# Moving the context exponential, the router's arithmetic and the weight splits in a fused attention and expert kernel

## The chip, the cores and the metric

The kernel runs on one core of one Trainium2 chip. The metric is the device time of one execution in microseconds, here the median of three runs. The engines are TensorE (PE, with its weight loads as PEld), VectorE (DVE), ScalarE (ACT), GpSimd (POOL) and SyncE (SP), which issues most of the DMAs.

## What is computed

The reference is a gated block with two halves, over 32 batches of 256 tokens of 256 numbers. Cut to what matters:

```python
def attention(x, context, w_qkv, w_proj, b_proj):          # 16 heads of 16
    q, k, v = split_heads(x @ w_qkv.T)
    k, v = concat([ctx_k, k]), concat([ctx_v, v])          # 77 context + 256 own keys
    p = softmax(q * 16 ** -0.5 @ k.T)
    return merge_heads(p @ v) @ w_proj.T + b_proj

def experts(x, router_gate, gate_w, up_w, down_w):         # 8 experts, 2 per token, capacity 2560
    probs = softmax(x @ router_gate)
    topw, topi = top_k(probs, 2); topw /= topw.sum(-1) + 1e-9
    ...                                                    # per expert: its best tokens, silu(x gate) * (x up) @ down

x = x + tanh(g_xattn) * attention(layernorm(x), ctx, ...)
x = x + tanh(g_ffn) * experts(layernorm(x), ...)
```

## The kernel before

The kernel has two stages, one after the other. In the first, about 1,450 us, the 32 batches go through attention, second layer norm and router, and the expert weights are scaled by 64 and split into a high and a low fp16 part on the side. In the second, about 1,250 us, tiles of 256 rows go through the experts. The change touches the first stage alone.

**The schedule of the first stage** is written out by hand. Every engine has a loop over batches, and in it 16 slots, one for each head (`body(b)` with `for h in range(H)`, from L483, L654, L717, L929, L1205 on). All engines go through the same slots in the same order, each at its own pace, held together by semaphores. `due(b, h, slot)` says which batch has a piece of work in this slot: the number of a slot counts from the batch's first head, so slot -27 is slot 5 of two batches earlier, and slot 40 is slot 8 of two batches later. Below, "slot 7" is the place in the 16.

**PE** does in a slot: `scores` (two fp16 matmuls into a bank of `pair`, 11 to 12 slots ahead, of which only DVE's row maximum is kept); `turned_scores` of the next slot's head, which is two matmuls into `self_ps` (keys on the partitions, 512 columns) and one into `ctx_ps` (the 77 context keys); in slots 0 to 2, 4 to 6, 8 to 10 and 12 to 14 a third of the product with the values (`o_ps`); and one step of the projections through the one PSUM tile `misc`, by the table `USES` (L33): x in slot 4, q in 8, k in 11, v in 2, the row maxima in 9, 13, 1 and 5, the turning back of the output (`back0`, `back1`) in 12 and 3, o in 6, the output projection in 10, the second norm's row in 0, the router in 7, the count of expert positions in 15. `self_ps` and `ctx_ps` have one buffer each: PE writes the next head's scores when ACT's exponential has read this one's (`wait(pe, self_exp, g)` L843, `wait(pe, ctx_exp, g)` L847).

**ACT** in a slot (L717 to L771): first the exponential of `self_ps` (L724), then whatever copy the slot has out of `misc` or `o_ps` (`take`, L711, which waits until PE's step of the slot before has filled it; L752 for `oTs`), the router's exponential (slot 9, L758), the fp16 copy of a weight piece (slots 7, 8 and 13, L761), and at the slot's end the exponential of `ctx_ps` (L771):

```python
act.wait_ge(self_scored, g + 1)                         # L722
act.activation(p[:, s % 8, 0:2]..., self_ps[:], ACT.Exp).then_inc(self_exp, 1)
...                                                     # copies out of PSUM, router, weights
act.wait_ge(ctx_scored, g + 1)                          # L770
act.activation(p[0:NC, s % 8, 2], ctx_ps[0:NC, 0:N], ACT.Exp).then_inc(ctx_exp, 1)
```

**DVE** has four quarters in a slot (`between`, L1167): the row maximum of the `pair` bank (L1086) comes after quarter 0, and the other pieces hang on a slot and a quarter. Those are: first norm (statistics L1071, L1077, the epsilon L1079, the row L1176), the division by the softmax's sum (`o_evac`, L1088), the residual (L1185), the second norm (L1195), and the router (`route`, L1103, in the order of the table `ROUTE`, L1163). The router finds the two best experts by comparing all pairs of the eight: greater, equal and earlier, added, summed to a rank (L1118 to L1125). A `link.wait()` makes DVE wait for its own earlier pieces.

**POOL** (L654 to L679) takes the inverse root of the two norms (L658, L661, slots 1 and 12), splits x, q, k, the context keys and o into fp16 parts (`split`, L605: a copy, then a subtraction), scales the weight pieces (L648, slots 0, 2, 3), subtracts their fp16 copies (L652, slots 10, 12, 14), and scatters the rows to DRAM (L602, slots 3, 5, 7, 9).

**SP** issues the other DMAs of the first stage in the slots of L483 to L509, each behind its own semaphore. A batch's three weight pieces are loaded at slot -6 (L503) and stored at slot 16 (L507).

Of the kernel before, what the change touches and what calls it, by code (L numbers as in the profile page):

```python
# [4 lines left out]
F32, F16, BF16, I32, U16 = mybir.dt.float32, mybir.dt.float16, mybir.dt.bfloat16, mybir.dt.int32, mybir.dt.uint16  # L5
ALU = mybir.AluOpType
# [31 lines left out]
W_SCALE, W_HIGH, W_LOW = (0, 2, 3), (7, 8, 13), (10, 12, 14)  # L38
SCATTER = (51, 53, 55, 57)

# [63 lines left out]
def flamingo_block(nc, x, ctx_kT, ctx, g_xattn, g_ffn, wqkvT, wprojT, b_proj, router_w, gate_w, up_w, down_w, out):  # L104
# [7 lines left out]
    with ctx_stack:  # L112
# [22 lines left out]
        before = sb("before", [128, 8, 8])  # L135
        slot_num = sb("slot_num", [128, 2])
        tok_of = sb("tok_of", [128, 2])
# [27 lines left out]
        lg = sb("lg", [128, 2, 8])  # L165
# [3 lines left out]
        gt = sb("gt", [128, 2, 8, 8])  # L169
        eq = sb("eq", [128, 2, 8, 8])  # L170
        rank = sb("rank", [128, 2, 8])
        oh = sb("oh", [128, 2, 2, 8])
        ohp = sb("ohp", [128, 2, 2, 8])
        pg = sb("pg", [128, 2, 2])
# [7 lines left out]
        ohs = sb("ohs", [128, 2, 8])  # L182
        ohe = sb("ohe", [128, 2, 8])
# [112 lines left out]
        ve1_ready, rs1_ready, ve2_ready, rs2_ready = sem("ve1_ready"), sem("rs1_ready"), sem("ve2_ready"), sem("rs2_ready")  # L296
# [9 lines left out]
        ex_ready, sel_ready, idx_ready = sem("router_exp"), sem("sel_ready"), sem("idx_ready")  # L306
# [262 lines left out]
        def _(pool):  # L569
# [17 lines left out]
            chain(pool.memset(before[:], 1.0))  # L587
            chain(pool.affine_select(out=before[:], in_=before[:], compare_op=ALU.is_gt, fill=0.0, base=0,
                                     pattern=[[1, 8], [-1, 8]], channel_multiplier=0))
# [3 lines left out]
            chain(pool.iota(iscr[:, 128:256], [[-1, 128]], base=128, channel_multiplier=1))  # L593
            chain(pool.iota(tokTi[:], [[16 * 128, 4], [1, 128]], base=0, channel_multiplier=0))
# [49 lines left out]
            def scale_weights(b, n):  # L644
                if n == 0:
                    pool.wait_ge(s_w[b.par], 48 * (b.half + 1))
                    settle(pool, pool_waits_over)
                pool.tensor_scalar(wst[:, b.par, n], wst[:, b.par, n], WS, None, ALU.mult).then_inc(w_scaled, 1)  # L648

            def low_weights(b, n):  # L650
                pool.wait_ge(w_high, 3 * b.n + n + 1)
                pool.tensor_tensor(wout[:, b.par, 3 + n], wst[:, b.par, n], wout[:, b.par, n], ALU.subtract).then_inc(w_split, 1)  # L652

            def body(b):  # L654
                for h in range(H):
                    if n := due(b, h, -31):
                        pool.wait_ge(ve1_ready, n.n + 1)
# [14 lines left out]
                    for k in range(3):  # L672
                        if n := due(b, h, W_SCALE[k]):
                            scale_weights(n, k)
                        if n := due(b, h, W_LOW[k]):
                            low_weights(n, k)
# [30 lines left out]
        def _(act):  # L707
# [9 lines left out]
            def body(b):  # L717
                for h in range(H):
                    if bh := head_due(b, h, 0):
                        n, s = bh  # L720
                        g = n.n * H + s
                        act.wait_ge(self_scored, g + 1)  # L722
                        wait(act, pv_done, 4 * n.n + s // 4 - 1)
                        act.activation(p[:, s % 8, 0:2].rearrange("p k q -> p (k q)"), self_ps[:], ACT.Exp).then_inc(self_exp, 1)  # L724
                    if n := due(b, h, USES["x"] + 1):
# [32 lines left out]
                    if n := due(b, h, USES["router"] + 2):  # L758
                        act.wait_ge(emptied, use(n, "router") + 1)
                        act.activation(ex[:], lg[:], ACT.Exp).then_inc(ex_ready, 1)  # L760
                    for k in range(3):  # L761
                        if n := due(b, h, W_HIGH[k]):
                            act.wait_ge(w_scaled, 3 * n.n + k + 1)
                            if k == 0:
                                wait(act, s_wst[n.par], 16 * n.half)
                            act.copy(wout[:, n.par, k], wst[:, n.par, k]).then_inc(w_high, 1)
                    if bh := head_due(b, h, 0):
                        n, s = bh
                        g = n.n * H + s
                        act.wait_ge(ctx_scored, g + 1)  # L770
                        act.activation(p[0:NC, s % 8, 2], ctx_ps[0:NC, 0:N], ACT.Exp).then_inc(ctx_exp, 1)  # L771
# [263 lines left out]
        def _(dve):  # L1035
# [6 lines left out]
            link(dve.tensor_copy(tok_of[:], slot_num[:]))  # L1042
# [23 lines left out]
            def norm_stats(step, src, mv, ve, ready):  # L1066
# [8 lines left out]
                if step == 1:  # L1075
                    for t in (0, 1):
                        link.note(dve.bn_aggr(mv[:, t], stats[:, t]))  # L1077
                else:
                    dve.tensor_scalar(ve[:], mv[:, :, 1], EPS, None, ALU.add).then_inc(ready, 1)  # L1079
# [21 lines left out]
            mine, other = bc(pr[:], 3, [128, 2, 8, 8]), bc(pr[:], 2, [128, 2, 8, 8])  # L1101

            def route(b, step):  # L1103
# [4 lines left out]
                if step == 0:  # L1108
                    dve.tensor_tensor(lg[:], logits, bc(lmax[:], 2, [128, 2, 8]), ALU.subtract).then_inc(emptied, 1)
                elif step == 1:  # L1110
                    dve.wait_ge(ex_ready, b.n + 1)
# [5 lines left out]
                elif step == 4:  # L1117
                    link.note(dve.tensor_tensor(gt[:], other, mine, ALU.is_gt))  # L1118
                    link.note(dve.tensor_tensor(eq[:], other, mine, ALU.is_equal))
                elif step == 5:  # L1120
                    link.note(dve.tensor_tensor(eq[:], eq[:], bc(before[:], 1, [128, 2, 8, 8]), ALU.mult))
                elif step == 6:
                    link.note(dve.tensor_tensor(gt[:], gt[:], eq[:], ALU.add))
                elif step == 7:
                    link.note(dve.tensor_reduce(rank[:], gt[:], AX, ALU.add))  # L1125
                elif step == 8:
                    for c in (0, 1):
                        link.note(dve.tensor_scalar(oh[:, c], rank[:], float(c), None, ALU.is_equal))
                    dve.tensor_scalar(sel[:], rank[:], 1.0, None, ALU.is_le).then_inc(sel_ready, 1)
                elif step == 9:  # L1130
                    for c in (0, 1):
                        link.note(dve.tensor_tensor(ohp[:, c], oh[:, c], pr[:], ALU.mult))
                elif step == 10:
                    link.note(dve.tensor_reduce(pg[:], ohp[:], AX, ALU.add))
                    link.note(dve.tensor_tensor(ohs[:], ohp[:, 0], ohp[:, 1], ALU.add))
                    link.note(dve.tensor_tensor(ohe[:], oh[:, 0], bc(iota8[:], 1, [128, 2, 8]), ALU.mult))
                elif step == 11:
                    link.note(dve.scalar_tensor_tensor(den[:], pg[:, 0], 1e-9, pg[:, 1], ALU.add, ALU.add))
                    link.note(dve.tensor_reduce(row[:, par, :, C + 3:C + 4].rearrange("p t a -> p (t a)"), ohe[:], AX, ALU.add))
# [322 lines left out]
```

## Time and profile before

| what | us |
|---|---|
| runs of the kernel: median (lowest to highest of 3) | 2796.71 (2792.99 to 2799.23) |
| the profiled execution, its own time | 2772.68 |
| its span, first to last instruction | 2770.9 |
| first stage, from the first exponential to the last batch's end | 1453.0 |
| PE busy, in all | 2481.7 (90% of the span) |
| DVE, ACT, POOL busy, in all | 1515.2, 1082.8, 917.1 |

The sums below are made on the profiled execution, which was 24 us shorter than the median of the runs. Times in the timeline are from the span's start. "[0.94 <-ACT p L771]" behind an instruction means that its engine was idle for 0.94 us before it, and that ACT's instruction of line 771 on tile `p` ended that wait. PE's clock is shown as the granted share of 2.4 GHz.

### The profile page before, as it was taken

The page shows a single profiled execution, that of the slowest core. Times are in us where ns is not written, and L with a number is a line of the kernel's source. Part 1 is how long each engine was busy: PE and PEld are TensorE (multiplying, and loading weights), DVE is VectorE, ACT ScalarE, POOL GpSimd, SP SyncE. Part 2 cuts the span into 40 slices and gives each one's busy share as a digit, 9 for nine tenths or more (in the row PEclk, how much of TensorE's full clock was granted, in tenths as well). Part 3 has the DMA queues.
Part 4 walks back from the last instruction along what each step waited for, and adds up shares of the span by engine and source line. Part 5 has one row for each costly group of instructions (what it writes and reads, how often), then busy time and mean ns, then how long its engine had stood idle before and what let it go on. Part 6 is the DMA issues. An engine that isn't in the chain of part 4 may idle for free. (4 is left out here: it accounts for less than half of the span.)

```text
span 2770.9 us, 59840 instructions
## 1 busy us (share of the span) xinstructions
PE 2481.7 (90%) x19217; PEld 1616.8 (58%) x19217; DVE 1515.2 (55%) x4724; ACT 1082.8 (39%) x2748; POOL 917.1 (33%) x870
## 2 busy tenths in 40 slices
PE   3888888888888988888889596999999999999998
PEld 1333333434343433343333475888888888888887
DVE  3354655555455555555554585555555555555555
ACT  1444444444444444444444132333333333333333
POOL 4344454454445444444443102211121121112112
PEclk8676786677667666776675698999999999999999
DMA  3333433333334333433331402424323324242412
GB/s 90 93 106 99 115 108 104 102 111 108 102 102 111 100 109 99 113 102 109 98 111 62 164 17 31 124 33 125 93 63 80 76 32 123 34 121 34 125 31 31
DMA packets 215649, 248.98 MB, mean 90 GB/s; under 512 B 56866, under 2 KB 198947, under 8 KB 215587
## 3 DMA queue, kind: packets, MB, share of 16 engines
q1 hardware_dynamic: 188994, 212.53, 25.9%
q0 software_dynamic: 26592, 35.67, 7.3%
q8 instruction: 34, 0.56, 0.1%
q14 instruction: 29, 0.23, 0.0%
HBM read 326.22 MB, written 101.22 MB: 154 GB/s over the span
## 5 line engine op out<-in xcount | busy, mean ns | idle before, releaser
L807 PE MATMUL pair<-eTh,wb 128*128 128x256 f16 x4544 | 684.0, 273 | 1.5 <-DVE eTl L1313 1.5
L1086 DVE TENSOR_REDUCE negall<-pair 128x2 f32<-128x666 f32 x512 | 425.3, 837 | 172.7 <-PE pair L807 172.5
L794 ACT ACTIVATE sg<-pair 128x256 f32<-128x256 f32 x568 | 217.6, 383 | 714.4 <-PE pair L807 714.4
L1400 DVE TENSOR_TENSOR h<-sg,pair 128x256 f32<-128x256 f32 x568 | 239.0, 421 | 464.3 <-ACT sg L794 463.4
L692 POOL DMA_INDIRECT out<-y,toki x130 | 202.0, 1554 | 837.4 <-DVE y L1323 785.6
L807 PEld LDWEIGHTS pair<-eTh,wb 128*128 128x128 f16 x4544 | 445.9, 99 | 53.1 <-DVE eTl L1313 1.9
L807 PE MATMUL pair<-eTl,wb 128*128 128x256 f16 x2272 | 434.9, 273 | 0.0
L724 ACT ACTIVATE p<-self_ps 128x512 f32<-128x512 f32 x512 | 303.7, 593 | 257.9 <-PE self_ps L807 255.9
L807 PE MATMUL o_ps<-p,va 128*32 128x256 f32 (+1 forms) x3072 | 342.2, 530 | 0.0
L807 PE MATMUL pair<-kst,qst 48*128 48x333 f16 x1024 | 306.6, 393 | 30.3 <-DVE negall L1086 19.5
L807 PE MATMUL ctx_ps<-qst,kst 49*77 49x256 f16 x512 | 184.8, 361 | 122.2 <-ACT p L771 121.9
L807 PE MATMUL self_ps<-qst,kst 49*128 49x256 f16 x1024 | 258.7, 345 | 2.9 <-ACT p L724 1.4
L807 PE MATMUL o_ps<-wb,hh 128*128 128x256 f16 x1120 | 230.3, 273 | 20.5 <-DVE hl L1318 20.5
L807 PEld LDWEIGHTS pair<-eTl,wb 128*128 128x128 f16 x2272 | 222.8, 98 | 26.1
L1318 DVE TENSOR_TENSOR hl<-h,hh 128x256 f16<-128x256 f32 x568 | 236.9, 417 | 0.1
L807 PE MATMUL ctx_ps<-wb,hh 128*128 128x256 f16 x1152 | 235.4, 272 | 1.3 <-ACT hh L782 0.7
L807 PEld LDWEIGHTS ctx_ps<-qst,kst 49*77 49x77 f16 x512 | 67.3, 131 | 284.7 <-ACT p L771 275.9
L782 ACT CAST hh<-h 128x256 f16<-128x256 f32 x568 | 225.3, 397 | 0.2 <-DVE h L1400 0.2
L771 ACT ACTIVATE p<-ctx_ps 77x256 f32<-77x256 f32 x512 | 191.6, 374 | 0.4
L807 PEld LDWEIGHTS pair<-kst,qst 48*128 48x128 f16 x1024 | 61.5, 101 | 175.1 <-issue 120.7
L807 PE MATMUL ctx_ps<-wb,hl 128*128 128x256 f16 x576 | 156.9, 272 | 0.0
L807 PE MATMUL o_ps<-wb,hl 128*128 128x256 f16 x560 | 153.2, 273 | 0.0
(252 smaller groups left out, 3546.3 us busy)
## 6 DMA issues: line engine op xcount, KB each, us to landing
wb<-wsplit SPq DMA_DIRECT2D x73, 3072.0 KB, 12.1
wsplit<-wout SPq DMA_DIRECT2D x32, 768.0 KB, 6.2
xe<-slots SPq DMA_DIRECT2D x72, 260.0 KB, 2.7
kst<-k_turn SPq DMA_DIRECT2D x64, 252.0 KB
qst<-q_turn SPq DMA_DIRECT2D x64, 192.0 KB, 3.4
k_turn<-ks SPq DMA_DIRECT2D x32, 336.0 KB, 2.4
xb<-x SPq DMA_DIRECT2D x32, 256.0 KB
q_turn<-qs SPq DMA_DIRECT2D x32, 256.0 KB, 2.1
```

Of the source, the lines that this page charges most:

```text
L692: pool.indirect_dma_start(out=out[:], out_offset=bass.IndirectOffsetOnAxis(ap=toki[:, t.par, s:s + 1], axis=0), in_=y[:, t.par, s], in_off ...
L724: act.activation(p[:, s % 8, 0:2].rearrange("p k q -> p (k q)"), self_ps[:], ACT.Exp).then_inc(self_exp, 1)
L771: act.activation(p[0:NC, s % 8, 2], ctx_ps[0:NC, 0:N], ACT.Exp).then_inc(ctx_exp, 1)
L782: act.copy(hh[:, c % 4], h32[:, c % 2]).then_inc(hhi_done, 1)
L794: act.activation(sg[:, c % 2], bank[c % 4 // 2][:, c % 2, 0:TS], ACT.Silu, scale=1.0 / WS).then_inc(silu_done, 1)
L807: return pe.matmul(out_, l, r, start=start, stop=stop, **kw)
L1086: dve.tensor_reduce(negall[:, at_:at_ + 2], bank[s % 2][:, :, 0:NK], AX, ALU.max, negate=True).then_inc(maxed, 1)
L1318: dve.tensor_tensor(hl[:, c % 4], h32[:, c % 2], hh[:, c % 4], ALU.subtract).then_inc(hlo_done, 1)
L1400: dve.tensor_tensor(h32[:, c % 2], sg[:, c % 2], bank[c % 4 // 2][:, c % 2, TS:2 * TS], ALU.mult).then_inc(mult_done, 1)
```

## The change

- **ACT**: the exponential of `ctx_ps` goes right behind that of `self_ps`, ahead of the slot's other work. The router's exponential moves from slot 9 to slot 8, reads the logits from PSUM with the negated maximum as its bias (one activation for each of the two token tiles instead of one in all), and frees `misc` itself. The weight pieces' fp16 copies (slots 7, 8, 13) are replaced by their scaling (slots 0, 2, 8), which now waits for the weights' load.
- **POOL**: the scaling (slots 0, 2, 3) and the subtraction (slots 10, 12, 14) are replaced by copy and subtraction together (slots 1, 3, 9). POOL adds the epsilon ahead of each inverse root, which DVE did.
- **DVE**: the router uses `max` and `max_index` over the eight probabilities, one each for each token tile, in place of the comparison of all pairs; several pairs of instructions become one; the token numbers come from a table. The pieces are spread: one step for one quarter, mostly in quarters 2 and 3, and the two halves of each norm stand in two quarters.

```diff
-W_SCALE, W_HIGH, W_LOW = (0, 2, 3), (7, 8, 13), (10, 12, 14)
+W_SCALE, W_SPLIT = (0, 2, 8), (1, 3, 9)
+STATS1, NORM1 = ((-32, 0), (-32, 3)), ((-30, 2), (-30, 3))
+O_OUT = ((13, 0), (13, 1)), ((20, 0), (20, 1))
+RESIDUAL, STATS2, NORM2 = (27, 0), ((27, 2), (28, 2)), ((29, 2), (29, 3))
+ROUTE = ((40, 0), (41, 2), (41, 3), (42, 2), (42, 3), (43, 2), (43, 3), (44, 0), (44, 2), (44, 3), (45, 2), (45, 3), (46, 2),
+         (48, 2), (49, 0), (49, 2), (49, 3))
...
-            def scale_weights(b, n):
-                if n == 0:
-                    pool.wait_ge(s_w[b.par], 48 * (b.half + 1))
-                    settle(pool, pool_waits_over)
-                pool.tensor_scalar(wst[:, b.par, n], wst[:, b.par, n], WS, None, ALU.mult).then_inc(w_scaled, 1)
+            def split_weights(b, n):
+                pool.wait_ge(w_scaled, 3 * b.n + n + 1)
+                if n == 0:
+                    wait(pool, s_wst[b.par], 16 * b.half)
+                settle(pool, pool_waits_over)
+                split(wout[:, b.par, n], wout[:, b.par, 3 + n], wst[:, b.par, n], w_high, w_split, 3 * b.n + n + 1)
-            def low_weights(b, n):
-                pool.wait_ge(w_high, 3 * b.n + n + 1)
-                pool.tensor_tensor(wout[:, b.par, 3 + n], wst[:, b.par, n], wout[:, b.par, n], ALU.subtract).then_inc(w_split, 1)
...
                     if n := due(b, h, 28):
-                        pool.wait_ge(ve2_ready, n.n + 1)
+                        pool.wait_ge(mv2_ready, n.n + 1)
+                        settle(pool, pool_waits_over)
+                        pool.tensor_scalar(ve2[:], mv2[:, :, 1], EPS, None, ALU.add).then_inc(eps2, 1)
+                        pool.wait_ge(eps2, n.n + 1)
                         pool.tensor_tensor(rs2[:], ve2[:], mhalf[:], ALU.pow).then_inc(rs2_ready, 1)
...
                         act.activation(p[:, s % 8, 0:2].rearrange("p k q -> p (k q)"), self_ps[:], ACT.Exp).then_inc(self_exp, 1)
+                    if bh := head_due(b, h, 0):
+                        n, s = bh
+                        g = n.n * H + s
+                        act.wait_ge(ctx_scored, g + 1)
+                        act.activation(p[0:NC, s % 8, 2], ctx_ps[0:NC, 0:N], ACT.Exp).then_inc(ctx_exp, 1)
...
-                    if n := due(b, h, USES["router"] + 2):
-                        act.wait_ge(emptied, use(n, "router") + 1)
-                        act.activation(ex[:], lg[:], ACT.Exp).then_inc(ex_ready, 1)
+                    if n := due(b, h, USES["router"] + 1):
+                        act.wait_ge(lmax_ready, n.n + 1)
+                        for t in (0, 1):
+                            last = act.activation(ex[:, t], misc[:, t * 8:t * 8 + 8], ACT.Exp, bias=lmax[:, t:t + 1])
+                        last.then_inc(emptied, 1)
...
+                            act.mul(wst[:, n.par, k], wst[:, n.par, k], WS).then_inc(w_scaled, 1)
...
                 elif step == 4:
-                    link.note(dve.tensor_tensor(gt[:], other, mine, ALU.is_gt))
-                    link.note(dve.tensor_tensor(eq[:], other, mine, ALU.is_equal))
+                    settle(dve, dve_waits_over)
+                    for t in (0, 1):
+                        link.note(dve.max(best[:, t], pr[:, t]))
                 elif step == 5:
-                    link.note(dve.tensor_tensor(eq[:], eq[:], bc(before[:], 1, [128, 2, 8, 8]), ALU.mult))
+                    settle(dve, dve_waits_over)
+                    for t in (0, 1):
+                        link.note(dve.max_index(best_at[:, t], best[:, t], pr[:, t]))
                 elif step == 6:
-                    link.note(dve.tensor_tensor(gt[:], gt[:], eq[:], ALU.add))
+                    link.note(dve.tensor_tensor(oh[:].rearrange("p c t e -> p t c e"), bc(best_at[:, :, 0:2], 3, [128, 2, 2, 8]),
+                                                iota8[:].unsqueeze(1).unsqueeze(1).to_broadcast([128, 2, 2, 8]), ALU.is_equal))
+                    link.note(dve.tensor_copy(row[:, par, :, C + 3], best_at[:, :, 0]))
...
```

## Rows read from the trace of the kernel before

**Rows 1.** The page: its first line, and the granted clock in 40 slices.

```profile
span 2770.9 us, 59840 instructions
...
PEclk8676786677667666776675698999999999999999
```

**Rows 2.** Stretches: us; busy PE, PEld, DVE, ACT, POOL; clock, DMA share, GB/s.

```profile
329.24:370.79 41.55, 34.93 (x273) 16.01 (x273) 25.01 (x68) 20.23 (x48) 21.02 (x23) 0.82 0.41 117
370.79:415.31 44.52, 38.49 (x272) 17.45 (x273) 24.81 (x69) 20.33 (x49) 21.35 (x23) 0.73 0.38 110
415.31:464.87 49.56, 44.25 (x269) 19.11 (x269) 25.88 (x68) 20.42 (x48) 22.61 (x24) 0.61 0.37 105
64.14:1517.16 1453.02, 1275.40 (x8423) 560.38 (x8422) 775.56 (x2038) 645.79 (x1521) 652.65 (x671) 0.68 0.36 103
1517.16:2770.90 1253.74, 1188.17 (x10704) 1046.75 (x10696) 718.22 (x2635) 430.85 (x1216) 234.99 (x157) 0.97 0.30 75
```

**Rows 3.** Waits in the first stage: total us, times, longest us.

```profile
PE ctx_ps L807 <- ACT p L771: 121.9, 243, 1.1
...
PE pair L807 <- DVE negall L1086: 18.1, 31, 1.1
```

**Rows 4.** Timeline of slot 7: start, us, instruction, idle before it.

```profile
762.07 0.59 ACT L714 COPY oT<-misc 128x512 f32<-128x512 f32 x1 [1.05 <-PE misc L820]
...
762.55 0.62 ACT L766 CAST wout<-wst 128x512 f16<-128x512 f32 x1
...
763.07 0.38 ACT L771 ACTIVATE p<-ctx_ps 77x256 f32<-77x256 f32 x1
...
763.50 0.30 PE L807 MATMUL ctx_ps<-qst,kst 49*77 49x256 f16 x1 [1.08 <-ACT p L771]
```

**Rows 5.** Timeline of slot 3.

```profile
752.48 0.58 ACT L737 COPY va<-misc 128x512 f32<-128x512 f32 x1 [3.42 <-PE misc L807]
...
752.96 0.59 ACT L752 COPY oTs<-o_ps 128x512 f32<-128x512 f32 x1
...
753.88 0.43 PE L807 MATMUL ctx_ps<-qst,kst 49*77 49x256 f16 x1 [0.77 <-ACT p L771]
754.24 1.11 PE L897 MATMUL misc<-ident,oTs 128*128 128x128 f32 x4
```

**Rows 6.** Groups of the first stage: busy us, mean ns of one, idle before.

```profile
L771 ACT ACTIVATE p<-ctx_ps 77x256 f32<-77x256 f32 x511 | 191.2, 374 | 0.4
L648 POOL TENSOR_SCALAR wst<-wst 128x512 f32<-128x512 f32 x96 | 144.0, 1509 | 0.0
...
L1123 DVE TENSOR_TENSOR gt<-gt,eq 128x128 f32<-128x128 f32 x30 | 51.4, 1715 | 1.0
...
L1119 DVE TENSOR_TENSOR eq<-pr 128x128 f32<-128x128 f32 x30 | 9.3, 310 | 0.0
```

**Rows 7.** Timeline of slots 12 to 15.

```profile
735.83 0.72 POOL L661 TENSOR_TENSOR rs<-ve,mhalf 128x2 f32<-128x2 f32 x1 [9.05 <-DVE ve L1079]
...
737.20 1.15 POOL L609 TENSOR_TENSOR ks<-kf,ks 128x512 f16<-128x512 f32 x1
...
737.60 2.06 DVE L1195 TENSOR_SCALAR row<-xr,mv,rs 128x256 f32<-128x256 f32 x2
...
738.31 2.36 POOL L652 TENSOR_TENSOR wout<-wst,wout 128x512 f16<-128x512 f32 x2
...
739.59 1.59 DVE L1086 TENSOR_REDUCE negall<-pair 128x2 f32<-128x666 f32 x2
...
740.48 0.46 PE L807 MATMUL pair<-kst,qst 48*128 48x333 f16 x1 [0.86 <-DVE negall L1086]
```

**Rows 8.** Three stretches, slots 3 to 5 of another batch, columns as in rows 2.

```profile
703.00:704.00 1.00, 0.25 (x4) 0.00 (x0) 0.00 (x0) 1.00 (x3) 0.00 (x0) 1.00 0.00 0
...
706.00:707.00 1.00, 0.55 (x6) 0.47 (x3) 1.00 (x3) 0.14 (x1) 0.00 (x0) 0.68 0.03 9
707.00:708.00 1.00, 1.00 (x8) 0.37 (x6) 0.16 (x1) 0.32 (x1) 0.00 (x0) 0.50 0.00 0
```

More of the change, by code:

```diff
@@ L1074, in norm_stats @@
                 settle(dve, dve_waits_over)
[L1075 to L1079, printed above, removed]
+                for t in (0, 1):
+                    last = dve.bn_aggr(mv[:, t], stats[:, t])
+                last.then_inc(ready, 1)
             def row_max(b, s):
@@ L1160, in route, with flat @@
                     dve.tensor_copy(idx[:, par], idxf[:]).then_inc(idx_ready, 1)
-            ROUTE = {(40, 2): (0,), (41, 2): (1,), (41, 3): (2,), (42, 0): (3,), (42, 1): (4,), (42, 2): (5,), (42, 3): (6, 7),
-                     (43, 0): (8,), (43, 1): (9,), (43, 2): (10,), (43, 3): (11,), (44, 0): (12,), (44, 1): (13,),
-                     (48, 3): (14,), (49, 0): (15,), (49, 1): (16,), (49, 2): (17,)}
+            def flat(a):
+                return a[:].rearrange("p c t e -> p c (t e)")
             def between(b, h, quarter):
-                for step, (slot, part) in enumerate(((-32, 0), (-32, 2), (-32, 3))):
+                for step, (slot, part) in enumerate(STATS1):
                     if quarter == part and (n := due(b, h, slot)):
@@ L1185, in between @@
                     dve.scalar_tensor_tensor(xrow, misc[:], tgx[:, 0:1], xrow, ALU.mult, ALU.add).then_inc(emptied, 1)
-                for step, (slot, part) in enumerate(((27, 2), (28, 0), (28, 2))):
+                for step, (slot, part) in enumerate(STATS2):
                     if quarter == part and (n := due(b, h, slot)):
@@ L1189, in between @@
                             dve.wait_ge(emptied, use(n, "proj") + 1)
-                        norm_stats(step, xr[:, n.par], mv2, ve2, ve2_ready)
-                if quarter == 2 and (n := due(b, h, 29)):
-                    dve.wait_ge(rs2_ready, n.n + 1)
-                    wait(dve, s_scat[n.par], 64 * n.half)
-                    for t in (0, 1):
-                        last = dve.tensor_scalar(row[:, n.par, t, 0:C], xr[:, n.par, t], mv2[:, t, 0:1], rs2[:, t:t + 1], ALU.subtract, ALU.mult)
-                    last.then_inc(row_ready, 1)
-                if quarter == 0 and (n := due(b, h, 40)):
-                    dve.wait_ge(filled, use(n, "router") + 1)
-                    link.note(dve.tensor_reduce(lmax[:], logits, AX, ALU.max))
-                for (slot, part), steps in ROUTE.items():
-                    if quarter == part and (n := due(b, h, slot)):
-                        for step in steps:
-                            route(n, step)
+                        norm_stats(step, xr[:, n.par], mv2, mv2_ready)
+                for t, (slot, part) in enumerate(NORM2):
+                    if quarter == part and (n := due(b, h, slot)):
+                        if t == 0:
+                            dve.wait_ge(rs2_ready, n.n + 1)
+                            wait(dve, s_scat[n.par], 64 * n.half)
+                        link.note(dve.tensor_scalar(row[:, n.par, t, 0:C], xr[:, n.par, t], mv2[:, t, 0:1], rs2[:, t:t + 1], ALU.subtract, ALU.mult))
+                        if t == 1:
+                            link.wait()
+                            dve.sem_inc(row_ready, 1)
+                for step, (slot, part) in enumerate(ROUTE):
+                    if quarter == part and (n := due(b, h, slot)):
+                        route(n, step)
             def body(b):
```

115 lines of the change are left out of this document (49 added, 66 removed).

## The prediction

> **What bounds the kernel now.** I read the granted clock over the page's slices first: it lies between 0.6 and 0.8 in the first half and at 0.9 or more in the second [rows 1]. The last two stretches say the same by stage [rows 2]: 1453 us of attention at a mean of 0.68, that is a mixture of 1.2 GHz (0.5) and 2.4 GHz (1.0), and 1254 us of experts at 0.97. Nothing in the second stage is touched, so the forecast is made for 32 batches of 1453 / 32 = 45.4 us.
>
> Inside the first stage PE is busy for 1275 of 1453 us, DVE for 776, ACT for 646, POOL for 653. PE is the bound, but not a full one, and it loses time in two ways. The first is waiting: in the list of waits one line stands far above all others of PE, the context matmul that waits for ACT's exponential, 121.9 us in 243 waits [rows 3], 3.8 us a batch. The next, scores that wait for DVE's row maximum, has 18.1. The second is the clock: three neighbouring batches of the same work take 41.55, 44.52 and 49.56 us at 0.82, 0.73 and 0.61 [rows 2]. The reader should see that the batch with the best clock is the one in which PE is least busy (34.9 of 41.6 us): it is not short of work, it works faster.
>
> The cause of the waits is the order on ACT. In slot 7 the copy of `oT`, which can start only when PE's step has ended, and a weight copy (0.59 and 0.62 us) stand ahead of the context exponential (0.38), and PE's next context matmul comes after 1.08 us of idling [rows 4]. The exponential's own input had been there since the slot before.
>
> **The change part by part.**
>
> *Context exponential first.* It runs right behind the self exponential, before ACT has to wait for the step. In slot 7 the 1.08 us go whole: PE's router step needs only the `oT` copy, which ends at 762.66, about when PE comes to it. In slot 3 they don't: the turning back needs `oTs`, whose copy ends at 753.55, and it started at 754.24 [rows 5]. So there the step moves up by 0.6 us, and the wait's rest turns into one for `oTs`; at the faster clock, where PE arrives sooner, less is won, and I write off 0.3 us a batch. In slot 14 what the wait frees is taken by the wait for the row maximum that follows it (0.86 us) [rows 7]; I write off 0.12 a batch. Sum: 121.9 - 32 x 0.42 = 108 us. The cover of the moved copies is PE's third of the value product; where a slot has none (3, 7, 11, 15) they are exposed, and 3 is the one that I found.
>
> *Weights.* ACT does three scalings instead of three copies of the same 128x512 (0.62 us each) [rows 4], so ACT is even. POOL loses 3 x (1.51 + 1.18) = 8.1 us a batch (its scaling [rows 6]; half of the 2.36 for two subtractions [rows 7]) and gains three copies and three subtractions; a copy costs between nothing and what the subtraction costs (1.15), so 3.5 to 7.1 us. POOL has room, so this is no time by itself. On ACT the scaling of slot 0 waits for the load, where POOL waited before; what is queued behind it is the next self exponential, and PE behind that. The load is issued six slots or some 17 us (6/16 of a batch) earlier and SP's order isn't changed. I take nothing. The store can only go out sooner.
>
> *Router.* The addition that takes 1.72 us [rows 6] goes, with the other comparisons (0.31 us and more each) and some ten short ones; four `max` and `max_index` come, which the trace does not show: between nothing and 0.31 each (the 128-element comparison; theirs have 8) [rows 6], nearer to the lower end, so 0.7 in all. With the epsilons DVE is some 4 us a batch lighter. It is not the bound (776 of 1453), so this counts only where PE waits for it: 18 us in all [rows 3]. ACT's exponential moves a slot earlier, now behind DVE's maximum; that is a wait of one short DVE operation (at most the 0.31 above) at the start of slot 8, and PE's long q step covers it.
>
> *Epsilon on POOL.* The small addition has no row; between nothing and the 1.15 us of a whole subtraction. The inverse root ended at 736.55 and DVE used it at 737.60 [rows 7], so up to 1.05 us are covered, and 0.1 us a batch (3 us) is the most that is left. I take nothing.
>
> *DVE's spread, POOL's new places.* In slots 13 and 14 DVE's two halves of the second norm took 2.06 us against POOL's subtractions, both row maxima came late and PE idled for 0.86 us [rows 7]. POOL's weight subtraction leaves this place, the k split stays: I take half of the 18.1, 9 us.
>
> The addition on DVE that took 1.72 us ran against POOL's scaling, while one of its shape took 0.31 [rows 6]. The Trainium skill (SBUF — State Buffer, Who interferes with whom) has it that a DVE instruction with two SBUF inputs, or in a 2-port mode, and a GpSimd instruction that reads SBUF block each other. By that rule the first norm's row in slot 2 would now meet the weight split of slots 1 and 3, at worst a subtraction of 1.15 us a batch or 37 us, so the sum below would be 80 instead of 117.
>
> Direct sum: 108 + 9 = 117 us, 3.7 a batch.
>
> *The clock.* It is seen to fall in one place [rows 8]: at 1.0 PE is busy for a quarter of a microsecond, while it waits for ACT in slot 3; for half of one in slot 4; there the clock falls, and at 0.5 PE is busy throughout. So the waits that go are part of what costs PE the clock. What that is worth comes from the three batches [rows 2]. Batches per us are 1/49.56 = 0.02018 at 0.61 and 1/41.55 = 0.02407 at 0.82; on a straight line between them 0.73 gives 44.7 (measured 44.5), so I carry it to both levels: 55.2 us for a batch wholly at 0.5, 36.5 wholly at 1.0. ACT's times don't hang on PE's clock, so 3.7 us come off both: 51.5 and 32.8. At today's 0.68 (0.36 of the time at the full clock) a batch takes 1 / (0.36/32.8 + 0.64/51.5) = 42.7, where the line of before gives 46.6. At 0.78 it is 39.0, at 0.72 41.2, at 0.84 37.1, at 0.92 34.8.
>
> Which one? One batch comes to 0.82 with all its waits [rows 2]. Without them the falls in slots 3 to 8 become rarer; those behind slots 14 and 15, where DVE still holds PE up, stay. I take 0.78: 46.6 - 39.0 = 7.6 us a batch, 32 x 7.6 = 243.
>
> The profiled execution took 2772.7, which becomes 2530; the runs' median is 24 longer, and I leave that difference: 2797 - 243 = 2554, so **2555 us**.
>
> **The rivals.**
>
> *The clock stays.* Slots 3, 4, 6, 12 and 0 have nothing but the value product and fp32 turns, and the fall seen above [rows 8] is in one; if it comes from them and not from the waits, only the direct sum is left: 2797 - 117 = 2680. For it: batches of equal waits differ in clock by 0.2. Against it: the fall follows PE's longest wait. The Trainium skill (TensorE: Matmul & The Clock Gate, Part 4: PE-mode transpose) says that a transpose does not count as PE being busy for the clock, which speaks for this rival; no row here separates the two.
>
> *The clock goes nearly full.* If the falls behind slots 14 and 15 go as well, 0.92 gives 11.8 us a batch, 378 in all: 2420. For it: DVE is lighter just there. Against: the k split still blocks the second norm's row.
>
> *Slower: the clock falls.* A step that now exposes its copy (slot 3) or DVE's chain at slots 13 to 15 leaves PE idle at another place, and the low level lasts longer. It decides where 51.5 and 32.8 mix to 46.6: 18% at the full clock, a mean of 0.59. At 0.55 a batch takes 48.7, 67 us more in all: 2865. For it: the batch at 0.61 is near. Against: nothing that I found adds idle time to PE.
>
> *No change.* ACT could be held at its new waits (the load in slot 0, the maximum in slot 8) so that the exponential is as late as before. That takes 3.7 us a batch, and ACT is idle for 807 of 1453 us [rows 2]. 2797.
>
> **How the numbers follow.** Forecast, with a clock of 0.72 to 0.86, 2480 to 2625: 0.58. Clock stays or rises less, 2625 to 2720: 0.22. Nearly full, 2350 to 2480: 0.13. No change 0.02. Slower 0.05. The range takes in the forecast, the direct sum alone and most of the nearly full clock: 2430 to 2690; about 0.17 is left out below and above. 0.2% (5.6 us) is about what a measurement of this kernel can tell from no change. Faster 0.93, same 0.02, slower 0.05.
>
> **What would show it.** Right: PE's wait for the context exponential falls from 121.9 to under 20 us; ACT's `oT` copy in slot 7 comes behind both exponentials; the first stage's clock is over 0.72 and the stage is under 1270 us; the second stage stays at 1254. DVE's busy time falls by some 130 us. Wrong: a clock at 0.68 with the waits gone (first rival); a new wait of PE for `oTs` or `xr` as large as the old; ACT idle before the weight scaling of slot 0.

## The result and the profile after

The changed kernel took 2400.48 us (median of 4 runs, 2396.48 to 2402.1), the kernel before 2794.85 beside it. The ratio is 0.8595, with a 95% interval from 0.8561 to 0.8628: 394 us faster. The forecast was 2555, its range began at 2430. The direction was right, and so were the two ways in which PE loses time; their sizes were not, and the gain was 1.6 times the forecast one. The profiled execution's own time is 2400.45 us. Of the kernels below, one run of `a_fill14` and three of the four of `b_fill`, its profiled one too, were disturbed ones: the ratios leave them out, and `b_fill` is read without a ratio.

The page of the changed kernel, its span and the granted clock in 40 slices, beside [rows 1]:

```profile
span 2398.5 us, 59637 instructions
...
PEclk9898888889888988897599899999999999999999
```

The row of sixes and sevens in the first half has become one of eights and nines. The stretches tell the same by stage, as in [rows 2] (length, busy time and count of PE, PEld, DVE, ACT, POOL, granted clock, DMA share, GB/s): two neighbouring batches, the first stage, the second.

```profile
467.00:502.20 35.20, 31.04 (x271) 15.67 (x271) 21.58 (x60) 20.34 (x50) 18.93 (x24) 0.84 0.51 139
502.20:535.30 33.10, 28.82 (x271) 14.91 (x271) 21.16 (x59) 20.28 (x51) 18.90 (x24) 0.91 0.52 147
65.60:1144.40 1078.80, 950.16 (x8423) 479.35 (x8422) 663.28 (x1769) 642.63 (x1551) 577.15 (x733) 0.87 0.50 140
1144.40:2398.50 1254.10, 1187.07 (x10704) 1046.07 (x10696) 715.76 (x2618) 431.20 (x1219) 235.06 (x158) 0.97 0.30 74
```

The first stage took 1453.0 us and takes 1078.8; the second took 1253.7 and takes 1254.1. Read PE's column first: it idled for 1453.0 - 1275.4 = 177.6 us and idles for 1078.8 - 950.2 = 128.6. That is 49 us less. The other 325 us are busy time: the same matmuls take 950 us instead of 1275, at a clock of 0.87 instead of 0.68. So the change took away waits, and seven eighths of what it brought came as shorter busy time at a higher clock.

PE's waits in the first stage (total us, times, longest), beside [rows 3]:

```profile
PE pair L809 <- DVE negall L1086: 47.7, 40, 1.9
PE misc L899 <- ACT oTs L758: 20.4, 29, 0.8
PE misc L809 <- DVE o L1097: 18.4, 30, 0.6
PE misc L809 <- DVE xr L1182: 13.3, 29, 0.5
```

The wait for the context exponential, 121.9 us, is gone without a rest. The wait for the row maximum grew from 18.1 to 47.7, and one for `oTs` came. The timeline shows both. First slot 7, beside [rows 4], then slot 3, beside [rows 5]:

```profile
482.48 0.37 ACT L730 ACTIVATE p<-ctx_ps 77x256 f32<-77x256 f32 x1
483.24 0.58 ACT L715 COPY oT<-misc 128x512 f32<-128x512 f32 x1 [0.40 <-PE misc L822]
483.38 0.27 PE L809 MATMUL ctx_ps<-qst,kst 49*77 49x256 f16 x1
...
476.42 0.58 ACT L743 COPY va<-misc 128x512 f32<-128x512 f32 x1 [2.83 <-PE misc L809]
476.90 0.59 ACT L758 COPY oTs<-o_ps 128x512 f32<-128x512 f32 x1
477.55 0.66 PE L899 MATMUL misc<-ident,oTs 128*128 128x128 f32 x4 [0.73 <-ACT oTs L758]
```

In slot 7 the exponential now ends ahead of the `oT` copy, and PE's context matmul finds it ready. In slot 3 `oTs` still stands behind the `va` copy, and PE now waits for it for 0.73 us.

Slots 13 and 14, beside [rows 7]:

```profile
497.88 1.16 POOL L609 TENSOR_TENSOR ks<-kf,ks 128x512 f16<-128x512 f32 x1
497.99 1.07 DVE L1137 TENSOR_TENSOR row<-best,den 128x4 f32<-128x4 f32 x1
498.98 0.40 DVE L1193 TENSOR_SCALAR row<-xr,mv,rs 128x256 f32<-128x256 f32 x1
499.64 0.85 DVE L1086 TENSOR_REDUCE negall<-pair 128x2 f32<-128x666 f32 x1
500.55 0.46 PE L809 MATMUL pair<-kst,qst 48*128 48x333 f16 x1 [1.55 <-DVE negall L1086]
```

A multiplication of four numbers per partition (L1137, the two weights times the inverse sum) takes 1.07 us, as long as POOL's k split beside it lasts; the row maximum comes late, and PE idles for 1.55 us where it idled for 0.86. What the clock does around it stands in windows of the same columns as above:

```profile
473.60:500.00 26.40, 22.80 (x218) 12.38 (x214) 14.67 (x40) 15.14 (x37) 15.66 (x19) 0.95 0.35 105
499.00:500.00 1.00, 0.01 (x2) 0.00 (x0) 0.85 (x4) 0.33 (x2) 0.04 (x1) 1.00 0.00 0
500.00:507.00 7.00, 6.45 (x42) 2.77 (x42) 5.64 (x18) 3.60 (x8) 2.66 (x4) 0.51 0.98 229
507.00:533.20 26.20, 22.55 (x228) 12.22 (x227) 15.63 (x42) 16.66 (x41) 16.24 (x20) 1.00 0.41 125
```

From slot 2 to slot 14 the clock is full but for a rest of the low stretch of the batch before (0.95). It falls behind the microsecond in which PE is busy for 0.01, stays at 1.2 GHz for seven (from 534.25, in the next batch, for ten) and comes back. Before, it also fell in slots 3 and 4 [rows 8]. That fall is gone, although PE still waits there: 0.73 us for `oTs` (477.55) and 0.45 for `o` (479.66), where it had been 0.94 and 0.45. Which of the waits that went had brought the clock down there is not shown. One fall a batch is left, behind the wait that grew.

### The profile page after: what moved, and what is told of

Read it like the earlier page. It is cut to its first block and busy times, and to the rows that moved or that the text cites. A ratio compares the mean times of both kernels' runs of the same rounds, so it can differ in the third digit from the quotient of the medians.

```text
span 2398.5 us, 59637 instructions
## 1 busy us (share of the span) xinstructions
PE 2157.9 (90%) x19217; PEld 1536.1 (64%) x19217; DVE 1400.0 (58%) x4436; ACT 1080.1 (45%) x2780; POOL 841.6 (35%) x933
## 5 line engine op out<-in xcount | busy, mean ns | idle before, releaser
L809 PE MATMUL pair<-kst,qst 48*128 48x333 f16 x1024 | 260.1, 340 | 60.7 <-DVE negall L1086 49.2
L809 PE MATMUL o_ps<-p,va 128*32 128x256 f32 (+1 forms) x3072 | 283.4, 446 | 0.0
L809 PE MATMUL self_ps<-qst,kst 49*128 49x256 f16 x1024 | 221.3, 301 | 5.9 <-DMA qst<-max_turn 4.0
L809 PE MATMUL ctx_ps<-qst,kst 49*77 49x256 f16 x512 | 156.6, 306 | 0.0
L602 POOL DMA_INDIRECT slots<-row,idx x128 | 131.1, 1024 | 34.7 <-issue 21.9
```

Of the source, the lines that this page charges most:

```text
L602: pool.indirect_dma_start(out=slots[:], out_offset=bass.IndirectOffsetOnAxis(ap=idx[:, b.par, c, t:t + 1], axis=0), in_=row[:, b.par, t], ...
L809: return pe.matmul(out_, l, r, start=start, stop=stop, **kw)
```

## The experiments

The times are medians. A ratio is to the kernel before, run on the same chip, with its 95% interval; from chip to chip the kernel before differs by up to 0.4%, so small differences between versions are read from the ratios. Window rows are those of the first stage, in the columns above.

**Which part of the change is it?** `b_ctx_first` is the kernel before with its context exponential moved, and nothing else; `a_ctx_last` is the changed kernel with it moved back.

```diff
     act.activation(p[:, s % 8, 0:2]..., self_ps[:], ACT.Exp).then_inc(self_exp, 1)
+    if bh := head_due(b, h, 0):
+        ...
+        act.activation(p[0:NC, s % 8, 2], ctx_ps[0:NC, 0:N], ACT.Exp).then_inc(ctx_exp, 1)
 ...
-    if bh := head_due(b, h, 0):
-        ...
-        act.activation(p[0:NC, s % 8, 2], ctx_ps[0:NC, 0:N], ACT.Exp).then_inc(ctx_exp, 1)
```

> The kernel before with one part of the change alone: the context exponential right behind the self exponential. Theory 1 (PE's idle time for this exponential is lost twice, directly and by the clock that falls after it): PE's wait for it goes from 121.9 us to under 15, the first stage's granted clock rises from 0.68 to over 0.80, the time is 2430 to 2560 us, that is at least 60% of the change's 394 us. Theory 2 (the router, the splits and the spread carry it): no more than the direct 110 us, so 2680 us or more, clock under 0.74.

> The changed kernel with the context exponential back at the end of ACT's slot, all else as changed. Theory 1: PE's wait for it is back at 100 us or more, the clock of the first stage falls to 0.76 or less, 2620 to 2760 us. Theory 2: at least half of the gain stays, under 2600 us.

`b_ctx_first` took 2424.94 us, ratio 0.8687 (0.8638 to 0.8736); `a_ctx_last` 2804.43, ratio 1.0079 (1.005 to 1.0109). The first stage and PE's largest waits of `b_ctx_first`:

```profile
66.27:1177.40 1111.13, 957.08 (x8422) 482.09 (x8422) 774.61 (x2039) 641.19 (x1521) 651.40 (x671) 0.89 0.47 135
...
PE pair L807 <- DVE negall L1086: 54.8, 56, 1.8
PE misc L807 <- DVE xr L1185: 35.7, 29, 1.3
```

and of `a_ctx_last`:

```profile
65.84:1539.39 1473.55, 1245.61 (x8423) 539.35 (x8422) 659.94 (x1769) 646.44 (x1551) 578.89 (x733) 0.70 0.36 102
...
PE ctx_ps L809 <- ACT p L773: 168.3, 349, 1.2
```

Five moved lines bring 362 of the 394 us. The rest of the change, without them, brings nothing (0.8% slower, with a context wait of 168.3 us for 121.9). On top of them it brings 2425 - 2400 = 25 us: DVE is 111 us lighter (774.6 to 663.3), but that counts only once PE is fast enough to come to `xr` ahead of it (35.7 us of waiting, 13.3 in the changed kernel). Which of the other parts, the router, the weights or the spread, brings these 25 us was not tested apart. One more row is worth a look: the wait for the row maximum is 54.8 us here, with DVE and POOL as they were. A faster PE alone is enough to make it grow from 18.1.

**Is it the clock, or is it the waits?** `b_fill` leaves the order on all engines as it was and gives PE more to do: idle matmuls into a part of a bank that holds nothing at that time, whose result nobody reads, eight in slot 7 among the turned scores of head 8 and six at the end of slot 14.

```diff
+    if s == 8:
+        for _ in range(8):
+            mm(o_ps[:, N:N + 128], tri[:], ones16[:], True, True)
...
+    if due(b, h, 14):
+        for _ in range(6):
+            mm(o_ps[:, N:N + 128], tri[:], ones16[:], True, True)
```

> The kernel before with such idle matmuls in two of its waits: 8 in slot 7 while PE waits for the context exponential (0.9 us a batch), 6 at the end of slot 14 (0.6 us a batch). All its waits stay. Theory 1: the falls in slot 7 and behind slot 14 become rarer, the clock of the first stage rises from 0.68 to 0.74 to 0.85, 2580 to 2720 us. If the kind of work sets the clock: 0.68 and 2780 to 2830 us.

It took 2647.04 us (2596.85 to 2694.35) where the kernel before took 2786.54. The highest of its runs is 76 us under the lowest of before (2769.9), so the sign is sure and the size is not.

```profile
67.20:1393.14 1325.94, 1153.31 (x8864) 541.91 (x8864) 772.93 (x2039) 642.58 (x1521) 652.64 (x672) 0.80 0.40 113
...
PE ctx_ps L807 <- ACT p L771: 108.0, 252, 1.0
```

Of the 121.9 us of context waits 108.0 are still there, PE executes 441 more matmuls, and it is busy for 122 us less than the 1275.4 of before [rows 2], at 0.80; it idles for 172.6 us, 5 less than before. So here the gain came almost wholly with the clock, and not as idle time saved: the idle matmuls were worth more than they cost.

**Is the fall behind slot 14 the next one?** `a_fill14` puts 14 such matmuls at the end of slot 14 of the changed kernel. `a_fill14_store` also stores the weight pieces six slots later (SP's `store_weights`, slot 6 for slot 0; 16 and 22 are counted from the batch's first head), and `a_store` does only that:

```diff
-                    if n := due(b, h, 16):
+                    if n := due(b, h, 22):
...
+                    if due(b, h, 14):
+                        for _ in range(14): mm(o_ps[:, N:N + 128], tri[:], ones16[:], True, True)
```

> The changed kernel with 14 matmuls of 128 columns more at the end of each slot 14, whose result nobody reads, where PE waits 1.57 us a batch for DVE's row maximum. No wait is taken away. If idle PE time makes the clock fall (theory 1): the clock no longer falls behind slot 14, the first stage's clock goes from 0.87 to 0.95 or more, a batch from 33.7 to about 30 us, 2270 to 2340 us in all, although PE has more to do. If the kind of work (the fp32 turns of the slots 12, 0 and 3) makes it fall: clock 0.87 as before and 2395 to 2430 us.

> The changed kernel with the 14 idle matmuls in slot 14 and the later store. DVE's wait stays at its full length, the load's wait goes. Theory 1: the clock falls nowhere, first stage at 0.95 or more, 2260 to 2340 us, although no wait on DVE was taken away and PE does more. If the load is late for another reason: 2400 us or more, as without the later store (2427).

> The changed kernel with the later store alone, the control for both: the max rows' load is no wait there while slots 0 to 2 run at half the clock, so 2385 to 2405 us and the clock of the changed kernel (0.87). If the store itself was what made the changed kernel slow: under 2360.

| | store at 16 | store at 22 |
|---|---|---|
| without idle matmuls | 2400.48, 0.8595 (0.8561 to 0.8628) | 2397.35, 0.8606 (0.857 to 0.8642) |
| with 14 in slot 14 | 2426.92, 0.8687 (0.8637 to 0.8737) | 2321.18, 0.8318 (0.8286 to 0.835) |

`a_fill14` alone missed. Its rows say why: PE's largest wait in the first stage, two stretches around the turn of a batch, and from the timeline of the first of them SP's issues and PE's wait:

```profile
PE self_ps L809 <- DMA qst<-max_turn: 51.7, 31, 2.2
...
514.00:524.00 10.00, 7.64 (x73) 3.93 (x74) 7.67 (x19) 6.03 (x15) 5.53 (x7) 1.00 0.94 233
524.00:534.00 10.00, 10.00 (x63) 4.92 (x63) 3.75 (x6) 5.67 (x13) 4.26 (x7) 0.54 0.25 77
...
517.22 0.38 SPq L430 DMA_DIRECT2D wsplit<-wout  x1
517.74 0.49 SPq L464 DMA_DIRECT2D qst<-max_turn  x1
523.50 0.39 PE L809 MATMUL self_ps<-qst,kst 49*128 49x256 f16 x2 [1.86 <-DMA qst<-max_turn]
```

The clock now stays full through the turn of the batch (1.00, where the changed kernel has its seven microseconds at 0.51). PE comes to the next turned scores sooner, and waits there for the load of the row maxima, which SP issues half a microsecond behind the store of 768 KB; it lands by 523.50. Behind that wait of 1.86 us the clock falls after all. The slow clock had covered the load. Take the store out of its way and the same 14 matmuls are worth 2397 - 2321 = 76 us; take it out without them, and it is worth nothing: at the lower clock PE comes to the load later. First stage of `a_fill14_store`, then of `a_store`:

```profile
67.70:1072.25 1004.55, 907.74 (x8856) 481.39 (x8856) 691.18 (x1769) 638.43 (x1551) 577.01 (x732) 0.96 0.53 150
```

```profile
64.31:1139.40 1075.09, 947.36 (x8423) 477.98 (x8422) 662.59 (x1768) 642.57 (x1551) 577.11 (x732) 0.87 0.50 140
```

**Do the fp32 turns count for the clock?** The rival "the clock stays" rested on slots with fp32 turns. `a_turn14_store` is `a_fill14_store` with eight turns in the place of the 14 matmuls.

```diff
-                        for _ in range(14): mm(o_ps[:, N:N + 128], tri[:], ones16[:], True, True)
+                        for _ in range(8): pe.transpose(o_ps[:, N:N + 128], ident[:], ident[:])
```

> As the run with 14 idle matmuls in slot 14 and the later store (2321 us, clock full), but with 8 idle fp32 turns (transposes of 128x128) in the same place, which take about as long. If a turn doesn't count as PE being busy for the clock: the fall behind slot 14 is there as without filling, first stage clock 0.84 to 0.91, 2360 to 2410 us. If it counts: clock 0.95 or more, 2315 to 2340 us.

It took 2323.4 us, ratio 0.8336 (0.8296 to 0.8376), beside 2321.18 with matmuls and 2397.35 with neither.

```profile
65.75:1068.51 1002.76, 908.59 (x8671) 481.50 (x8670) 690.65 (x1768) 636.92 (x1551) 577.11 (x732) 0.96 0.54 150
```

A clock of 0.96 with either: these turns held it as matmuls did. The Trainium skill (TensorE: Matmul & The Clock Gate, Part 4: PE-mode transpose) says that a transpose does not count as PE being busy for the clock in the same way, beside times for bf16; with the fp32 turns of this kernel, which the trace lists as matmuls, this run disagrees, and the measurement decides. The value product, the other work that this rival named, was not tested.

**Can the wait itself be taken away?** `a_spread` moves the second half of the second norm's row and the three router pieces behind it by three or four quarters of a slot, out of the k split's time; `a_spread_store` adds the later store.

```diff
-RESIDUAL, STATS2, NORM2 = (27, 0), ((27, 2), (28, 2)), ((29, 2), (29, 3))
-ROUTE = (... (44, 3), (45, 2), (45, 3), (46, 2),
+RESIDUAL, STATS2, NORM2 = (27, 0), ((27, 2), (28, 2)), ((29, 2), (30, 2))
+ROUTE = (... (44, 3), (46, 2), (46, 3), (47, 2),
```

> The changed kernel with DVE's wait in slots 13 and 14 thinned out: the second half of the second norm's row one slot later, three router steps one or two slots later. PE's wait for the row maximum in slot 14 should fall from 1.57 us a batch to under 0.6. If idle PE time at that place makes the clock fall: the fall behind slot 14 goes in most batches. But the first filler run showed that slots 0 to 2 at the full clock run into the max rows' load (1.7 us a batch), and a fall behind that. Theory 1a (this load is next in line): first stage clock 0.87 to 0.95, PE waits over 1 us a batch for the load, 2340 to 2430 us. Theory 1b (with the wait gone nothing is next): under 2330 us.

> The same with the 768 KB store of the split weights issued six slots later, in slot 6, so that it doesn't stand in the queue ahead of the max rows' load. Theory 1a: the wait for the load falls under 0.7 us a batch, the clock stays at 0.95 or more nearly throughout, 2250 to 2330 us. If the load is late for another reason (the stacks of q and k alone): no more than 15 us below the run without this.

`a_spread` took 2402.96, ratio 0.8616 (0.8583 to 0.8649): no difference to the change. `a_spread_store` took 2361.59, ratio 0.846 (0.8393 to 0.8528), better than either, but short of the expected 2250 to 2330. The rows of `a_spread`, with one turn of a batch:

```profile
64.22:1146.68 1082.46, 984.20 (x8423) 495.57 (x8422) 656.88 (x1768) 649.96 (x1551) 576.98 (x732) 0.83 0.50 139
...
PE pair L809 <- DVE negall L1086: 21.8, 38, 1.0
PE self_ps L809 <- DMA qst<-max_turn: 16.2, 10, 2.1
...
365.15 0.46 PE L809 MATMUL pair<-kst,qst 48*128 48x333 f16 x1 [0.64 <-DVE negall L1086]
...
344.65:365.13 20.48, 18.43 (x188) 9.82 (x186) 13.15 (x39) 13.30 (x34) 13.42 (x17) 1.00 0.36 115
365.13:375.37 10.24, 10.22 (x62) 4.59 (x62) 5.70 (x17) 5.06 (x13) 5.51 (x7) 0.50 0.89 221
```

PE idles for 98 us instead of 129, its wait for the row maximum fell from 47.7 to 21.8, and it gave all of it back in busy time (984 for 950), at a lower clock. Part of that is again the load (16.2 us where 4.0 were). The rest stands in the last three rows: the clock falls at the turn of the batch as before, now at a wait of 0.64 us in the place of 1.55, and this time for ten microseconds. In all, 0.83 over 1082 us means some 370 us at the low level, and the 0.87 of the changed kernel some 280. Neither of the two theories of the expectation fits: the wait was shortened, and the fall stayed. Why 0.64 us are enough here and 0.73 in slot 3 of the changed kernel are not stays open.

**More waits shortened, and then the clock.** `a_best` is `a_spread_store` with the `oTs` copy ahead of the `va` copy on ACT and the division of `o` in one quarter. `a_best_fill` adds 6 idle matmuls in slot 14 and 10 in slot 15, `a_best_fill15` 8 in slot 15 alone.

```diff
-O_OUT = ((13, 0), (13, 1)), ((20, 0), (20, 1))
+O_OUT = ((13, 0), (13, 0)), ((20, 0), (20, 0))
...
+                    for g, slot in enumerate(OT_SLOT):
+                        if n := due(b, h, slot):
...
+                            act.copy(oTs[:], o_ps[:]).then_inc(ot_out, 1)
...
+                    for slot, more in {14: 6, 15: 10}.items():
+                        if due(b, h, slot):
+                            for _ in range(more):
+                                mm(o_ps[:, N:N + 128], tri[:], ones16[:], True, True)
```

> The spread and the later store, and two waits more shortened: on ACT the copy of oTs ahead of the copy of v in slot 3, on DVE the division by the softmax's sum wholly ahead of the row maximum in slots 13 and 4. Theory 1: PE's waits for oTs (0.69 us a batch) and for o (1.07 in slots 4 and 13) fall by half or more, the clock stays full, 2220 to 2300 us. Rival: the row maximum is late for it by as much, and nothing is won over the run before.

> The version with the shortened waits and the later store, and idle matmuls again: 6 of 128 columns at the end of slot 14, 10 at the end of slot 15, where PE waits 0.82 us a batch for the row maximum. Its clock still falls behind slot 15. Theory 1 (the fall there comes from thin work and waiting, and both gains add): clock 0.95 or more in the first stage, a batch of 30 us or less, 2260 to 2320 us, below the 2321 of the idle matmuls without the shortened waits. If the two gains overlap: 2310 to 2350.

> The same with 8 idle matmuls in slot 15 alone. If these suffice: within 10 us of the run with 16. If the fall depends on the stretch of slots 13 to 15 as a whole: between that run and the 2350 us without any.

`a_best` took 2349.63, ratio 0.8436 (0.839 to 0.8481): a miss, the expected 2220 to 2300 had the clock nearly full. The rival of that expectation came closer: the waits for `oTs` and `o` are nearly gone, the wait for the row maximum is 39.3 us for the 23.1 of `a_spread_store`, and the two are not clear of each other's intervals. `a_best_fill` took **2302.83**, ratio 0.8268 (0.8231 to 0.8305), `a_best_fill15` 2310.17, ratio 0.8292 (0.8255 to 0.8329). With 8 idle matmuls in slot 15 alone the kernel is within 10 us of that with 16, so these nearly suffice. The first stage and the largest wait of `a_best`, then of `a_best_fill`:

```profile
65.56:1093.17 1027.61, 952.50 (x8423) 485.57 (x8422) 660.72 (x1769) 650.71 (x1551) 577.99 (x732) 0.86 0.52 147
...
PE pair L809 <- DVE negall L1086: 39.3, 76, 1.2
```

```profile
65.42:1049.48 984.06, 894.24 (x8919) 479.68 (x8918) 673.44 (x1769) 637.85 (x1551) 578.40 (x733) 0.97 0.56 153
...
PE self_ps L809 <- DMA qst<-max_turn: 35.6, 30, 2.5
```

`a_best` idles least of all variants without idle matmuls (75 us; 98 in `a_spread`, 129 in the changed kernel) and has no better clock than the change (0.86). Some 500 idle matmuls in all take it to 0.97 and make PE's busy time 58 us shorter. The best version, `a_best_fill`, is 98 us or 4% under the changed kernel. Its lead on `a_fill14_store` is not clear of noise (0.8268 and 0.8318, the intervals overlap), and the gains don't add: the shortened waits with the later store are worth 51 us, the idle matmuls with it 79, all together 98. The next wait is once more that for the load of the row maxima, 35.6 us, although the store is out of its way here. In one batch SP issues it at 277.25, just behind two loads of 252 KB for the k stack (276.33), and PE waits for it until 282.47; whether these two make it late was not tested.

## Why the prediction was right and wrong

**Context exponential first: right, and more so than forecast.** The 121.9 us went to nothing; the sign that the prediction named (under 20 us) is there. The doubt about slot 3 was right in kind and too small: I wrote off 0.3 us a batch and it is 20.4 us, 0.6 a batch.

**The direct sum was too large.** I summed 117 us; PE's idle time fell by 49. Most of the difference is in two waits: `oTs` came with 20.4, of which I had written off 9.6, and the row maximum, of which I took 9 off, grew by 29.6. I had reckoned with PE coming earlier in slot 3 alone; a PE that is faster everywhere comes earlier to every wait that is set by another engine.

**The row maximum.** "Against: the k split still blocks the second norm's row" saw the right pair of engines. The row L1137 takes 1012 ns in the first stage on average, and 162 at its shortest:

```profile
L1137 DVE TENSOR_TENSOR row<-best,den 128x4 f32<-128x4 f32 x30 | 30.4, 1012 | 1.0
...
L1137 DVE TENSOR_TENSOR row<-best,den x32: 162/1072/1080, 155.7 to 1172.3; 128x4 f32<-128x4 f32 x32
```

(the second row is the view of the tile `best`, with shortest, median and longest). The Trainium skill (SBUF — State Buffer, Who interferes with whom) says that a DVE instruction with two SBUF inputs and a GpSimd instruction that reads SBUF block each other; the 162 and 1072 ns agree. The place where I asked what this rule would cost, the first norm's row in slot 2, was not the one: that row (L1169) takes 441 ns in the changed kernel. It was one router piece that the change itself put beside the k split: moved away in `a_spread`, it takes 162 to 165 ns in every batch, and the wait falls from 47.7 to 21.8 us. It is not the whole wait, which is 54.8 in `b_ctx_first` without this piece. One reading of the prediction was wrong on the way: the addition of 1.72 us (L1123) ran beside POOL's weight subtraction (L652) in each of its long instances, and not beside POOL's scaling.

**Weights, router, epsilon: right, and worth as little by themselves as forecast.** These are lines of the first stage:

```profile
L773 ACT ACTIVATE wst<-wst 128x512 f32<-128x512 f32 x96 | 59.6, 621 | 0.0
L607 POOL CAST wout<-wst 128x512 f16<-128x512 f32 x96 | 58.4, 609 | 60.3 <-ACT wst L773 60.3
L1120 DVE MAX8 best<-pr 128x8 f32<-128x8 f32 x60 | 7.1, 161 | 4.6 <-DVE pr L1116 4.4
L1124 DVE FIND_INDEX8 best_at<-best,pr 128x8 uint32<-128x8 f32 x60 | 8.9, 160 | 0.0
...
L1124 DVE MATCH_VALUE_LOAD best_at<-best,pr 128x8 f32 x60 | 4.9, 82 | 4.6 <-DVE stats L1073 0.9 <-issue 0.2
L662 POOL TENSOR_SCALAR ve<-mv 128x2 f32<-128x2 f32 x31 | 6.8, 221 | 112.4 <-DVE mv L1078 112.4
```

ACT's scaling never waits for its load (0.0 idle before it). POOL's copy costs 0.61 us, between the ends of nothing and 1.15. A `max` costs 0.16 us, a `max_index` 0.16 and a load of 0.08 ahead of it; the four, 0.8 a batch, against the 0.7 that I took. The epsilon costs 0.22 and stays under its cover: DVE is never idle ahead of the two norms' rows that use the root. DVE's busy time fell by 112 us for 130. `a_ctx_last` shows that all of it without the exponential makes the kernel no faster.

**The clock: the step that failed.** "Without them the falls in slots 3 to 8 become rarer; those behind slots 14 and 15, where DVE still holds PE up, stay. I take 0.78." The fall behind slot 14 did stay. Those in slots 3 to 8 did not become rarer, they went (0.95 and 1.00 over those slots), and the stage came to 0.87. By the prediction's own formula 0.87 gives 1 / (0.74/32.8 + 0.26/51.5) = 36.2 us a batch for the 39.0 of 0.78, so this choice is 32 x 2.8 = 90 of the 131 us by which the stage came out under the forecast (1453.0 - 243 = 1210, measured 1078.8).

The other 41 us are the formula itself, as the difference of two errors. At 0.87 a batch took 1078.8 / 32 = 33.7 us for its 36.2, which is 80 us in all; and at 0.68 it starts from 46.6 where 45.4 were measured, which takes nearly 40 of them back. The end that was off is the full level. I carried 32.8 us out from batches at 0.61 to 0.82. The two batches above, 33.10 us at 0.91 and 35.20 at 0.84, give on a straight line in batches per us 30.7 wholly at 1.0, 2 us less. For the low level they give 50.9, but so far from 0.84 that this says little for the 51.5.

That the total missed by no more is in part luck. The 243 us of the forecast were 117 of waits and 126 of clock; the measured 374 are 49 and 325. The direct sum was 68 us too large and the clock's part 199 too small, and the first hid a third of the second.

The rest of the miss in the median, some 24 us, is that the profiled execution of before was shorter than its median by that much and that of after by nothing; I carried the difference over.

**The rivals.** "The clock goes nearly full", 2420 at a chance of 0.13, came closest, and by another road: with one fall a batch left, at 0.87 and not 0.92. "The clock stays", 2680 at 0.22, fell twice: the clock rose with the context waits gone, and turns held it in `a_turn14_store`. The sign of slower, a PE that waits in slots 13 to 15 for DVE, happened in full (47.7 us in the place of 18.1), and the seven to ten microseconds at the low level behind it are what it costs. It did not decide, since more falls went than it kept.

## What to carry to other kernels

Where the granted clock of a PE-bound stage is a mixture of its two levels, read PE's busy time for the same instruction count before its idle time: here the waits cost what they lasted and, behind some of them, a stretch at half speed, and of what the change won the second was over six times the first. Look for the places where the clock falls, ask of each whether its wait can go, and if it can't, try work of no use in it. A wait that only becomes shorter may leave the fall as it was, as in `a_spread`. Then expect the next wait to be one that the slow clock had covered, and test two edits together as well as apart: the later store and the idle matmuls were each worth nothing or less alone, and 79 us together.

## What the runs showed of the hardware that was not expected

- Idle matmuls made the kernel faster: with the later store, 14 a batch took the first stage from 1075.1 us to 1004.6 (0.87 to 0.96), 8 fp32 turns a batch to 1002.8.
- Fewer waits did not always give a better clock: `a_spread`, with 30 us less idling than the changed kernel, was granted 0.83 for 0.87 and took the same time.
- A DVE multiplication of 128x4 numbers took 162 to 165 ns where POOL did nothing beside it (`a_spread`) and 1072 beside a POOL subtraction.
- A load of 2 KB issued behind a store of 768 KB held PE up for 1.7 us a batch (51.7 us in 31 waits in `a_fill14`; 4.3 us with the store later, in `a_fill14_store`); the changed kernel, which comes there at the lower clock, waited for it for 4.0 us in all.
